# A graph network in fp32: K2 multiplied unsplit, no warm-up in front of Q, biases added on the way out

**Profile.** One profiled execution on the slowest core, in us unless ns is written; L12 is line 12 of the kernel. 1 busy time (PEld: TensorE's weight loads), 2 busy tenths in 40 slices (PEclk: granted clock), 3 DMA queues, 4 the chain that ended last, 5 costly groups with the idle time before them and its releaser, 6 DMA issues.

```text
span 197.0 us, 2814 instructions
## 1 busy us (share of the span) xinstructions
PE 186.0 (94%) x1015; PEld 132.5 (67%) x1015; DVE 158.7 (81%) x209; ACT 129.7 (66%) x188; POOL 13.5 (7%) x32
## 2 busy tenths in 40 slices
PE   7899999999999998995999998999999999999983
PEld 3499956667677675773776665766777666676671
DVE  5602799989999999769869889999789993995831
ACT  3505489695999866278969369874489961792421
POOL 7803000000000000003300000000000000000000
PEclk9999999999999999999799999999999999999999
DMA  5999999999988667947555924899968999300002
GB/s 147 341 313 375 419 403 423 369 363 383 344 353 336 248 225 261 383 200 231 195 216 195 416 53 188 324 403 348 371 265 319 424 421 378 165 0 0 0 3 80
DMA packets 8424, 53.57 MB, mean 272 GB/s; under 512 B 1334, under 2 KB 1334, under 8 KB 2268
## 3 DMA queue, kind: packets, MB, share of 16 engines
q1 hardware_dynamic: 8412, 53.41, 71.7%
HBM read 53.01 MB, written 0.39 MB: 271 GB/s over the span
## 4 chain that ended last, share of the span: by engine, by line
PE 67%; DVE 26%; issue 2%; ACT 1%; DMA 1%; POOL 0%; DVEq 0%
PE bank L761 44%; DVE w_lo L449 13%; PE bank L817 7%; PE bank L851 4%; DVE a_lo L466 2%; PE bank L1041 2%; PE bank L725 1%; PE bank L1024 1%; PE bank L746 1%; DMA x<-in_x 1%; PE bank L840 1%; PE bank L739 1%; DVE nmax L641 1%; PE bank L981 1%; PE bank L970 1%
## 5 line engine op out<-in xcount | busy, mean ns | idle before, releaser
L449 DVE TENSOR_TENSOR w_lo<-raw,w_hi 128x1024 fp32r<-128x1024 f32 x92 | 107.7, 1227 | 2.9 <-ACT w_hi L310 2.5
L310 ACT ACTIVATE w_hi<-raw 128x1024 fp32r<-128x1024 f32 x92 | 90.5, 1050 | 10.8 <-DMA raw<-in_weights 10.8
L761 PE MATMUL bank<-w_hi,a_hi 128*96 128x512 f32 x176 | 59.7, 404 | 2.1 <-DVE w_lo L449 2.1
L761 PE MATMUL bank<-w_lo,a_hi 128*96 128x512 f32 x176 | 58.3, 396 | 0.0
L761 PE MATMUL bank<-w_hi,a_lo 128*96 128x512 f32 x176 | 56.4, 395 | 0.0
L761 PEld LDWEIGHTS bank<-w_hi,a_lo 128*96 128x96 f32 x176 | 28.6, 163 | 12.4
L761 PEld LDWEIGHTS bank<-w_lo,a_hi 128*96 128x96 f32 x176 | 28.6, 163 | 12.1
L761 PEld LDWEIGHTS bank<-w_hi,a_hi 128*96 128x96 f32 x176 | 27.5, 164 | 13.5 <-DVE w_lo L449 3.3
L329 ACT ACTIVATE a_hi<-bank 128x384 fp32r<-128x384 f32 (+1 forms) x19 | 8.8, 480 | 11.2 <-PE bank L851 5.7
L817 PEld LDWEIGHTS bank<-qk,raw 128*128 128x128 f32 x128 | 14.4, 192 | 0.1
L817 PE MATMUL bank<-qk,raw 128*128 128x96 f32 x128 | 14.4, 275 | 0.0
(11 more groups left out here) (157 smaller groups left out, 142.1 us busy)
## 6 DMA issues: line engine op xcount, KB each, us to landing
raw<-in_weights SPq DMA_DIRECT2D x48, 1024.0 KB, 6.5
raw<-in_weights SPq DMA_DIRECT2D x4, 512.0 KB, 7.2
x<-in_x SPq DMA_DIRECT2D x2, 192.0 KB, 2.7
out_x<-x SPq DMA_DIRECT2D x2, 192.0 KB, 2.1
ev<-in_biases SPq DMA_DIRECT2D x3, 48.0 KB
edges_i<-in_edges SPq DMA_DIRECT2D x1, 19.5 KB, 10.1
bq<-in_bias_q SPq DMA_DIRECT2D x1, 4.0 KB, 9.8
late<-in_edge_rows SPq DMA_DIRECT2D x1, 13.0 KB
```

The costliest lines, as they stand in the source:

```text
L310: a.activation(w_hi[:, s % RING, :], raw[:, u % RAW, c, :], ACT.Copy).then_inc(hi_ready, 1)
L449: v.tensor_tensor(w_lo[:, s % RING, :], raw[:, u % RAW, c, :], w_hi[:, s % RING, :].bitcast(f32), ALU.subtract).then_inc(raw_used[u % RAW], 1)
L761: return t.matmul(psum[banks[j]][0:N, :], lhs[:, slot, k, :], rhs[:, (g0 + k) % RING, hcols(j)], start=start, stop=stop)
```

**Timings so far.**

| | before |
|---|---|
| time, median of 3 | 197.79 us (197.41 to 197.81) |
| profiled execution, time and span | 198.79 us, span 197.0 us |
| TensorE busy | 186.0 us (94%) |
| VectorE busy | 158.7 us (81%), of it 92 w_lo splits 107.7 us, 1,227 ns each |
| ScalarE busy | 129.7 us (66%), of it 92 w_hi copies 90.5 us, 1,050 ns each |
| DMA read | 53.01 MB, 271 GB/s over the span |
| granted TensorE clock, mean | 0.991 |

**Reference program.**

```python
h = jnp.maximum(_layernorm(x), 0.0)
q = h @ wq.T + bq
k = h @ wk.T + bk
v = h @ wv.T + bv
q2 = (q @ wiq.T + biq).reshape(N, H, D).transpose(1, 0, 2)   # N = 96, H = 16, D = 64
k2 = (k @ wik.T + bik).reshape(N, H, D).transpose(1, 0, 2)
v2 = (v @ wiv.T + biv).reshape(N, H, D).transpose(1, 0, 2)
scores = jnp.einsum('hnd,hmd->hnm', q2, k2) / sqrt(D) + mask[None]
attn = softmax(scores)
out = einsum('hnm,hmd->hnd', attn, v2).transpose(1, 0, 2).reshape(N, 1024) @ wo.T + bo
x = x + out
```

**Change tried.** K2 joins Q in being multiplied unsplit from the raw weights, with its result transposed. The group of zero matmuls between the first transposes and Q is gone. Units 0 to 4 are all loaded in halves; edges, five columns of biases and the edge weights come in one packed transfer behind unit 1. The biases of K, V, Q2 and K2 are no longer opened by a matmul: VectorE adds them per partition as it takes the transposed result out of PSUM. The scale of the scores moves into the addition of the mask. The first V2 chunk that stood between k2's transposes and the scores stands behind the scores.

```diff
-HALVED = 2
-WHOLE = 2 * FIRST_UNIT[K]
 
 BEFORE = {i: 2 * u for i, u in FIRST_UNIT.items()}
 
+WHOLE = [*range(BEFORE[Q], BEFORE[K]), *range(BEFORE[K2], BEFORE[V2])]
+SPLIT = [g for g in range(CHUNKS) if g not in WHOLE]
+SLOT = {g: n for n, g in enumerate(SPLIT)}
...
-            for u in range(HALVED):
+            for u in range(RAW):
                 for c, loaded in enumerate((first_loaded[u], raw_loaded[u])):
                     sp.dma_start(raw[:, u, c, :], weights[u, :, c * D:(c + 1) * D]).then_inc(loaded, 16)
-            load(HALVED, HALVED)
-            sp.wait_ge(cleared, 1)
-            for p in (0, 32, 64):
-                sp.dma_start(b_raw[p:p + 12, :], biases).then_inc(biases_loaded, 16)
-            sp.dma_start(edges_i[:, :, :], edges).then_inc(edges_loaded, 16)
-            sp.dma_start(bq[:, :], bias_q).then_inc(bq_loaded, 16)
-            sp.dma_start(rows_i, edge_rows).then_inc(rows_loaded, 16)
-            sp.dma_start(ew[:, :], edge_w.to_broadcast([N, 4])).then_inc(ew_loaded, 16)
-            for r in range(HALVED + 1, RAW):
-                load(r, r)
...
-            weights_hi(BEFORE[V])
+            weights_hi(BEFORE[K] + 5)
             wide_hi("qT", 1)
             weights_hi(BEFORE[V] + 4)
             copy_out(K)
-            weights_hi(BEFORE[Q2] + 3)
-            acts_hi("kT", 2)
             weights_hi(BEFORE[Q2] + 5)
             copy_out(V)
             weights_hi(BEFORE[Q2] + 8)
 
-            act.wait_ge(ew_loaded, 16)
-            step(a.activation(ews[:, 0, :], ew[:, :], ACT.Abs))
+            act.wait_ge(packed_loaded, 16)
+            step(a.activation(ews[:, 0, :], ew, ACT.Abs))
             step(a.activation(ews[:, 1, :], ews[:, 0, :], ACT.Exp, scale=-1.0))
             step(a.activation(ews[:, 2, :], ews[:, 1, :], ACT.Ln, bias=1.0))
-            weights_hi(BEFORE[K2] + 4)
-            acts_hi("vT", 0)
-            weights_hi(BEFORE[K2] + 5)
+            wide_hi("vT", 0, wide_v)
             copy_out(Q2)
-            weights_hi(BEFORE[V2] + 4)
-            transposed_out("q2T", 0, q2T, SCALE)
-            transposed_out("q2T", 1, q2T, SCALE)
-            weights_hi(BEFORE[V2] + 6)
-            copy_out(K2)
-            transposed_out("k2T", 0, k2T)
             weights_hi(BEFORE[V2] + 7)
...
+            def biased_out(name, i, tile):
+
+                for j in range(2):
+                    b = wait_full((name, j))
+                    v.tensor_tensor(tile[:, tcols(j), :], tview(b),
+                                    bcols[:, i, tcols(j)].unsqueeze(2).to_broadcast([P, HC, N]), ALU.add)\
+                        .then_inc(drained[b], 1)
...
             one_hot(oh_src, src)
-            weights_lo(BEFORE[K] + 6)
-            dve.wait_ge(bq_loaded, 16)
+            dve.wait_ge(bias_hi, 1)
+            v.tensor_tensor(b_parts[32:44, :], b_raw[32:44, :], b_parts[32:44, :].bitcast(f32), ALU.subtract)\
+                .then_inc(bias_lo, 1)
+            weights_lo(BEFORE[K] + 2)
+            dve.wait_ge(packed_loaded, 16)
             dve.wait_ge(wide_lo, 2)
-            for j in range(2):
-                b = wait_full((Q, j))
-                v.tensor_tensor(wide[:, tcols(j), :], tview(b), bq[:, tcols(j)].unsqueeze(2).to_broadcast([P, HC, N]),
-                                ALU.add).then_inc(drained[b], 1)
-            weights_lo(BEFORE[K] + 7)
+            biased_out("qT", Q, wide)
+            weights_lo(BEFORE[K] + 5)
             mark_same("eqA", 0)
             mark_same("eqA", 1)
-            weights_lo(BEFORE[K] + 8)
+            weights_lo(BEFORE[K] + 6)
             wide_low("qT", 1)
+            weights_lo(BEFORE[K] + 7)
             mark_same("eqB", 2)
             mark_same("eqB", 3)
             weights_lo(BEFORE[V] + 4)
...
-            acts_lo("kT", 2)
+            dve.wait_ge(wide_lo, 4)
+            biased_out("kT", K, wide)
...
-            weights_lo(BEFORE[K2] + 2)
-            acts_lo("vT", 0)
+            biased_out("vT", V, wide_v)
...
-            weights_lo(BEFORE[K2] + 5)
+            wide_low("vT", 0, wide_v)
...
-            weights_lo(BEFORE[V2] + 5)
-            transposed_out("k2T", 1, k2T)
+            weights_lo(BEFORE[V2] + 4)
+            dve.wait_ge(wide_lo, 6)
+            biased_out("q2T", Q2, q2T)
+            weights_lo(BEFORE[V2] + 6)
+            biased_out("k2T", K2, k2T)
...
-                v.tensor_tensor(S[:, heads, :], tview(b, N), mask[:, :].unsqueeze(1).to_broadcast([N, HC, N]), ALU.add)\
+                v.scalar_tensor_tensor(S[:, heads, :], tview(b, N), SCALE,
+                                       mask[:, :].unsqueeze(1).to_broadcast([N, HC, N]), ALU.mult, ALU.add)\
...
+            def open_whole(i):
 
                 for j in range(2):
-                    t.matmul(psum[FILL[i, j][0]][:, 0:HC * N], warm[:, 0:P], warm[:, 0:HC * N], start=True, stop=False)
-                for k in range(KC):
-                    u, c = divmod(2 * FIRST_UNIT[i] + k, 2)
+                    b = refill((i, j))
+                    settle(t.matmul(psum[b][:, 0:HC * N], warm[:, 0:P], warm[:, 0:HC * N], start=True, stop=False))
+
+            def whole(i, name, begin=0, end=KC):
+
+
+                for k in range(begin, end):
+                    u, c = divmod(BEFORE[i] + k, 2)
                     if k % HC == 0:
-                        wait_drained(("h0T", k // HC))
-                    if c == 0 and u < HALVED:
-                        pe.wait_ge(first_loaded[u], 16)
-                    elif c == 0 or u < HALVED:
-                        pe.wait_ge(raw_loaded[u], 16)
+                        wait_drained((name, k // HC))
+                    if u < RAW:
+                        pe.wait_ge((first_loaded, raw_loaded)[c][u], 16)
+                    elif c == 0:
+                        pe.wait_ge(raw_loaded[u % RAW], 16 * (u // RAW + 1))
                     for n in range(KC):
                         b = FILL[i, n // HC][0]
-                        ins = t.matmul(psum[b][:, n % HC * N:(n % HC + 1) * N], raw[:, u, c, n * P:(n + 1) * P],
-                                       wide[:, k, :], start=False, stop=(k == KC - 1 and n % HC == HC - 1))
-                        if k == KC - 1 and n % HC == HC - 1:
+                        last = k == KC - 1 and n % HC == HC - 1
+                        ins = t.matmul(psum[b][:, n % HC * N:(n % HC + 1) * N],
+                                       raw[:, u % RAW, c, n * P:(n + 1) * P], wide[:, k, :], start=False, stop=last)
+                        if last:
                             ins.then_inc(full[b], 1)
                     if k < KC - 1:
-                        ins.then_inc(raw_used[u], 1)
-                owed[0] = raw_used[u]
+                        ins.then_inc(raw_used[u % RAW], 1)
+                    else:
+                        owed[0] = raw_used[u % RAW]
...
-            keep_warm("eqA")
-            first_product(Q)
-            pe.wait_ge(sel_ready, 1)
-            pe.wait_ge(bias_lo, 1)
-            bias(K)
-            product(K, 0, "h0T", end=2, last=False)
+            open_whole(Q)
+            whole(Q, "h0T")
+            product(K, 0, "h0T", end=2, last=False, opens=True)
...
-            bias(K2)
-            product(K2, 2, "kT", end=2, last=False)
+            open_whole(K2)
+            whole(K2, "kT", 0, 2)
...
+            whole(K2, "kT", 6)
+            pe.wait_ge(sel_ready, 1)
+            pe.wait_ge(bias_lo, 1)
             bias(V2)
             product(V2, 0, "vT", end=2, last=False)
-            transpose_result("k2T", K2)
-            product(V2, 0, "vT", begin=2, end=3, last=False)
             for e in range(2):
                 wait_drained(("q2T", e))
                 wait_drained(("k2T", e))
...
                                        start=True, stop=True)
                         if c == HC - 1:
                             ins.then_inc(full[b], 1)
-            product(V2, 0, "vT", begin=3, end=6, last=False)
+            product(V2, 0, "vT", begin=2, end=6, last=False)
```

More of the change, by code:

```diff
@@ L29 @@
 CHUNKS = 2 * UNITS
-HALVED = 2
-WHOLE = 2 * FIRST_UNIT[K]
 BEFORE = {i: 2 * u for i, u in FIRST_UNIT.items()}
+WHOLE = [*range(BEFORE[Q], BEFORE[K]), *range(BEFORE[K2], BEFORE[V2])]
+SPLIT = [g for g in range(CHUNKS) if g not in WHOLE]
+SLOT = {g: n for n, g in enumerate(SPLIT)}
 EVENTS = [("h0T", 2), ("eqA", 2), ("eqB", 2), ("voids", 1), ("kT", 2), ("keyA", 2), ("keyB", 1),
-          ("counts", 1), ("vT", 2), ("countsT", 1), ("degrees", 1), ("q2T", 2), ("k2T", 2), ("scores0", 2), ("scores1", 2), ("probsT0", 2), ("probsT1", 2),
+          ("counts", 1), ("vT", 2), ("countsT", 1), ("degrees", 1), ("q2T", 2), ("scores0", 2), ("scores1", 2), ("probsT0", 2), ("probsT1", 2),
           ("headsT", 2), ("mean1T", 2), ("h1T", 2), ("rowsum", 1), ("hiddenT", 2), ("mean2T", 2), ("h2T", 2),
@@ L58 @@
     FILL["qT", _j] = FILL[Q, _j]
+    FILL["k2T", _j] = FILL[K2, _j]
 WARM = 13
@@ L64 @@
 KEYED = [(0, 5), (5, 9), (9, 13)]
```

(177 more changed lines are left out.)

**After the run.** New time over old: 0.9852, so faster.

The changed kernel takes 194.95 us (median of 4, 194.54 to 195.62) against 197.80 us before (median of 4, 197.41 to 198.73): 2.85 us faster, ratio 0.9852 with a 95% interval of 0.9808 to 0.9896.

What follows compares the result with a forecast made beforehand. TensorE was taken as the limit from the first weights to the softmax. Its terms, -2.4, +3.1, -1.4, -0.7, -1.1, -1.9, -1.0 and +0.7, made -4.7 us: 193.0 us forecast, within 191.0 to 195.6 us.

Steps and rivals of the forecast that it cites:

- the warm-up's 2.4 us: Ahead of Q: the 13 warm-up matmuls take 2.81 us on the chain; about 0.4 left as ReLU wait, so -2.4 us.
- +0.7 us for new waits in K: In K: last splits stand behind q's bias, low half and four comparisons on VectorE, while the product starts earlier; +0.7 us.
- the biases of K and V: In K and V: their bias pairs on TensorE go, 0.46 us each, within a term of -1.4 us.
- K2's price: At K2: unsplit costs what Q costs, 14.26 us, in place of four times 2.78 us for two chunks; +3.1 us.
- the bias matmuls and transposes that went: K, V and Q2 bias pairs go, K2's becomes an opening pair, -1.4 us; k2's transposes go, -0.7 us.
- -1.1 us for the low parts: Between 10 and 100 us: TensorE's waits for w_lo should vanish, -1.1 us.
- -1.9 us in the softmax: At the softmax: V2 chunk behind the scores and one VectorE split fewer fill most of 2.2 us of waits; -1.9 us.
- the clock's 1.0 us: Behind the softmax's wait: first 12 matmuls took 3.81 us against 2.78 elsewhere, at a lower granted clock; saved, -1.0 us.
- The rival that fell: In Q: clock falls during the ReLU wait without warm-up, costing about 7 us, so some 200.5 us; slower given 0.06.

**Why the prediction was right, and what in its sum was not.**

The prediction was 193.0 us, within 191.0 to 195.6, with 0.90 on faster. The measured 194.95 us are faster and in the range, near its slow end: the gain is 2.85 us where 4.7 were forecast. The direction came as the sum said for the middle of the attention; at its front the sum was wrong, and the width of the range covers that.

**The main cause** is that TensorE hardly waits any more between the voids (13 small matmuls inside V) and O (the product behind the softmax): it is idle for 0.3 us in place of 3.3 in that stretch, with 55.6 us of busy time in place of 55.7. VectorE's work there fell from 53.1 to 45.6 us, so that TensorE no longer waits for the low parts of weights; that is K2 unsplit, since with only the V2 chunk moved back VectorE still has 45.7 us. And the V2 chunk moved behind the scores fills the softmax's wait. With K2 split again and that chunk back, and the rest of the change kept, the kernel took 200.52 us against 198.01 before: without these two the change is a loss. With the chunk alone put back ahead of the scores it took 196.61 us. By the traces, from the voids to O, K2's split costs 2.5 us of that and the chunk 1.4 us.

What the rest of the change costs in that stretch can be estimated: before it was 58.99 us long, 1.4 us of it lost to a lower clock in that profile (below), so some 57.6 us, and with K2 split again and the chunk back it was 59.83 us. So the rest, the biases that moved to VectorE first of all (its work there rose from 53.1 to 56.3 us), would cost some 2.2 us by itself. No run has the biases alone, and the order of VectorE's work in the run with K2 split may have a part in it, so this share isn't shown.

**Failed step: the warm-up's 2.4 us.** The prediction counted the removal of the 13 zero matmuls ahead of Q as a gain, since they stood on the chain that ended last. Q did start 2.8 us earlier (7.79 us in place of 10.57). With the warm-up put back alone the kernel kept its ratio to the kernel before (0.9855 against 0.9852) and its span (193.3 us against 193.2). The step that failed is to read the chain's beginning as a sum: TensorE was busy on it, but the weight stream ran beside it with hardly any slack. The mean busy share of the 16 DMA engines is 0.94 to 1.04 in the stretches of 5 us from 5 to 40 us, K's weight units of 1 MB land 2.5 us apart at 421 to 426 GB/s, and K's third unit lands at 26.7 us whether its slot is freed at 15.1 or at 17.7 us. From there ScalarE and VectorE split K's last chunks one behind the other, and TensorE starts on them at 35.5 us, with the warm-up and without it. The Trainium skill, "Perfetto Trace Analysis", section "Roofline", names about 435 GB/s as what the 16 DMA engines bound a single active core to; the trace agrees, with 426 GB/s as the most in a stretch of 5 us up to 40 us.

**Mis-sized: +0.7 us for new waits in K.** The prediction expected them at K's last splits, which stand behind q's bias, its low half and four comparisons on VectorE. There TensorE waited 1.5 us. Another 0.7 us, which the sum did not name, stood at K's first chunk, whose load landed only at 20.4 us and was then split. With the comparisons moved behind K's last splits the 1.5 us were gone, the way from the first copy of K's third unit to the voids fell from 14.57 to 13.21 us, and the kernel took 193.95 us. Together with the warm-up's nothing, the front gives 0.67 us where the sum had 2.4 - 0.7 and the biases of K and V, some 2.6 us. Even the 0.67 us may be the stream's: K's third unit landed 0.7 us earlier than in the kernel before (27.3 us), and that moved by 1.4 us among kernels that load alike.

**Right: K2's price and what pays it.** 14.3 us unsplit (four pieces of 3.54 to 3.65 us in the chain) in place of 11.1, as Q had shown. TensorE's busy time being nearly equal before and after, the higher price, the bias matmuls and transposes that went, and the matmuls that no longer run at a lower clock roughly cancel. The two terms for waits, -1.1 us for the low parts and -1.9 us in the softmax, came true as far as the trace goes: from the voids to the scores TensorE idles 0.0 us in place of 1.1, and from the scores to O 0.3 us in place of 2.2.

**Right only in part: the clock's 1.0 us.** The sum took off 1.0 us for matmuls that ran at a lower clock behind the softmax's wait. In the profile of before, behind waits of 0.5 and 1.7 us, the granted clock is 0.50 (1.2 GHz) from 93 to 96 us, with 1.00 (2.4 GHz) up to 92 and again from 97 us on. Twelve matmuls took 3.81 us in place of 2.78 and four transposes ahead of them 0.88 us in place of 0.53, so 1.4 us in all. But not every execution has it. Of 13 further executions of the kernel before, six had a mean granted clock of 0.989 to 0.991 and took 198.93 to 199.43 us, seven had 1.00 and took 197.60 to 198.01. So the median before, 197.80 us, hardly held this loss: it is in the 3.8 us between the profiles and mostly not in the 2.85 us between the medians. The Trainium skill, "TensorE: Matmul & The Clock Gate", section "What's actually happening", says that the clock is set by how busy TensorE has been recently; the traces agree in that the drop stands behind a wait, but the same waits of 0.5 and 1.7 us left the clock at 1.00 in the profile of the kernel with K2 split again. What decides between the two stays open.

**The rival that fell.** The prediction held a slower kernel, 200.5 us, possible if the granted clock fell during Q without the warm-up ahead of it. It stays at 1.00 through Q, so Q at half speed did not come. The trace shows no wait of TensorE between the transposes, the opening pair and Q.

**What to carry to other kernels.**

A segment on the chain is worth its length only until the next runner-up takes over: before counting the removal of early work as a gain, look up when the data that the next stages need has landed, and whether the stream was already saturated. Where TensorE is busy 94% of a stretch and its partner 90%, work that costs TensorE 3 us more can still pay if it takes 7.5 us from the engine it waits for. And work with no dependence on a latency chain belongs behind the start of that chain, not ahead of it: here one chunk of 1.4 us was free on one side of the scores and full price on the other.

**What the runs showed of the hardware.**

The kernel before shows two times some 1.4 us apart, 197.60 to 198.01 and 198.93 to 199.43 us, with a mean granted clock of 1.00 and of 0.989 to 0.991. In its one profile, which has 0.991, the clock is 1.00 in every stretch but those behind the waits in the softmax; where it fell in the others isn't on record. So one profile can hold a loss that the median does not.

The landing of the same early weight unit, K's third, moved between 26.65 and 28.08 us in the profiles of the changed kernel and its four variants, none of which changed what is loaded ahead of it. The spread is there already at K's first unit, the fifth of the stream, whose first copy starts at 20.43 to 21.87 us; its cause stays open. From the first copy of K's third unit, 0.02 us behind its landing, to the voids four of the five took 14.55 to 14.57 us each, so between these profiles the stream alone moves the voids by up to 1.4 us.
